# First convolution's thirteen groups in consecutive halves, 22 transfers a half, second convolution one half earlier, and an own order of work for the first six halves

## The chip, the cores and the metric

One core of a Trainium2 chip runs the whole program. The metric is device time of one execution in microseconds, as the median of several runs. Besides these runs there is one profiled execution, whose trace is read below. TensorE is called PE in the profile, VectorE DVE, ScalarE ACT, GpSimd POOL; SP is the queue that starts plain transfers.

## What is computed

```python
def reference(x, src, dst, W1, b1, W2, b2, weight, w_ih, w_hh, b_ih, b_hh):   # N = 50000 nodes, 12500 edges, 128 features
    # block 1: two graph convolutions with self loops, then sigmoid, residual, layer norm
    x = layernorm(x + sigmoid(gcn(gcn(x, W1, b1), W2, b2)))
    # block 2: four levels of a gated graph network, residual, layer norm
    h = x
    for l in range(4):
        m = h @ weight[l]
        agg = segment_sum(m[src], dst, N)
        h = gru(agg, h)          # r, z = sigmoid(...), n = tanh(i_n + r * h_n), h' = (1 - z) * n + z * h
    return layernorm(x + h + x)

def gcn(x, W, b):                # norm = dinv[src] * dinv[dst], edges and loops
    return segment_sum((x @ W)[src] * norm, dst, N) + b
```

Most nodes have no incoming edge. For them both convolutions and all four levels are dense work on their own row alone. The 12500 edges (sorted by target) need gathered rows as well.

## The kernel before

**Dense part.** The nodes are cut into D = 49 tiles of 1024 rows (128 partitions x 8). A loop variable `d` runs over *halves* 0 to 50. In half `d` the kernel does, for several tiles at once, one part each: layer norm of tile d+1 (`stats1`, `aggr`, then the reciprocal root, then `norm1`), the first layer and its sigmoid for tile d+2 (`turned`, `first_layer`, `sig`, `u`), levels 1 and 2 of tile d (steps (d,0) and (d,2)) and levels 3 and 4's steps for tile d-1 ((d,1) and (d,3)), and the last norm of older tiles (`residual`, `norm2`). A *step* is one gated update of 128x1024: PE `gate` three times (reset, new, update), ACT `reset` and `update` (sigmoids) and `tanh`, DVE `gates_in` (L1706), `moved` (L1715), `gated` (L1722), `new_state` (L1733). Each half has up to four steps. Where a half is given times below, it runs from the start of the reset sigmoid of its step (d,0) on ACT to that of the next half; these starts are read off ACT's timeline.

Halves 0 to KEPT = 36 come from one loop in each engine's program, halves 37 to 50 from a second loop with another order. In the first loop a half in `GROUPED` takes its order from `grouped_half(d)`, any other the order written out in the loop's body.

**First convolution.** The 98 blocks of 128 edges make NC = 13 groups of 8 blocks (the last has 2). `FIRST` maps a half to the group that is worked in it; ACT scales a group's gathered rows one half ahead (`messages`, `own_rows` with `k = hop1(d + 1)`). Before, `FIRST` is 7 to 12 and 14 to 20: half 13 lies in `GROUPED` but has no group of its own. The **second convolution** starts at `H2 = max(FIRST) + 2` = 22; its group i has part 0 in half H2 + 2i and parts 1 to 4 in the four halves after that.

**GpSimd's program.** The gathers of the first convolution are 392 indirect transfers in one fixed order (`transfers`, L741 and after): 98 scatters of records (L673), then for each group its source rows, its records and its own rows (L630). GpSimd issues 10 of them at the start and then, for each half, `EACH` = 21: five, then `norms(d + 1)`, then the other sixteen. `norms` (L636 to L641, four instructions) computes the reciprocal root of the variances that DVE's `aggr` (L1663) delivered and scales the means (`nmP`); ACT's `norm1` waits for that (`nmr_P`). For tiles 1 to 6 (`BY_TABLE`) GpSimd has no part in it: ACT takes a square root (`deviations_P`, with a table load before and after it) and DVE refines it (`variances_P`, `scales_P`). So GpSimd first waits for the other engines at `norms(7)`, which stands in half 6 behind 10 + 6 x 21 + 5 = 141 transfers.

**Edge part.** After the dense part 126 small units of 128x512 follow, 100 of them groups of edges for the four levels.

The lines that matter most:

```python
FIRST = {7 + i + (i + 1) // 7: i for i in range(NC)}
H2 = max(FIRST) + 2
...
EACH, AHEAD, START = 21, 5, 10
transfers(0, START)
for d in range(D + 2):
    at = START + d * EACH
    transfers(at, at + AHEAD)
    if d + 1 < D and d + 1 not in BY_TABLE:
        norms(d + 1)
    transfers(at + AHEAD, at + EACH)
```

Of the kernel before, what the change touches and what calls it, by code (L numbers as in the profile page):

```python
# [5 lines left out]
def gcn_resnorm_ggnn_resnorm(  # L6
# [99 lines left out]
        return sum(p < q for p in LAST)  # L106


    FIRST = {7 + i + (i + 1) // 7: i for i in range(NC)}
    H2 = max(FIRST) + 2  # L110

    GROUPED = range(min(FIRST), max(FIRST) + 1)
# [2 lines left out]
    def hop1(d):  # L115

        return FIRST.get(d)
# [7 lines left out]
    with ctx:  # L125
# [134 lines left out]
        lnG = Norm("G", agG[:, :, :], rsG[:, :], nmG[:, :])  # L260
        eps_P, rstd_P, nmr_P = sem("eps_ready_P"), sem("rstd_ready_P"), sem("nmr_ready_P")

        BY_TABLE = range(1, 7)
        sdP = sb("sdP", [P, 2 * JD])
        sd_P = sem("sd_ready_P")
        eps_G, rstd_G, nmr_G = sem("eps_ready_G"), sem("rstd_ready_G"), sem("nmr_ready_G")
# [360 lines left out]
        def _(pool):  # L627
# [95 lines left out]
            pool.wait_ge(s_cols, 1)  # L723
            pool.wait_ge(s_recinit, 16)
            pool.wait_ge(s_dinv, 1)
            EACH, AHEAD, START = 21, 5, 10
            transfers(0, START)
            for d in range(D + 2):

# [67 lines left out]
        def _(pe):  # L797
# [193 lines left out]
            for d in range(KEPT + 1):  # L991
# [27 lines left out]
                if 1 <= d <= D:  # L1019
                    h = hT[(d - 1) % 2]  # L1020
                    pe.wait_ge(h_ready, done(d - 1, 1))
                    reset(d, 1, h)
                    new(d, 1, h)
                if 1 <= d <= D:
                    if 2 <= d < KEPT + 2:
                        pe.wait_ge(v_ready, d - 1)
                    elif d + 1 < D:
                        pe.wait_ge(u_ready, d + 2)
                    else:
                        pe.wait_ge(e_ready[2], d - 1)  # L1030
                    back(MU, h, JD, t_filled[1])
                    update(d, 1, h)


# [205 lines left out]
        def _(act):  # L1240
# [151 lines left out]
            def grouped_half(d):  # L1392
                i, k = hop1(d), hop1(d + 1)
                if i is not None:
                    turned_messages(i)
                norm2(d - 4, 0)
                reset(d, 0)
                norm2(d - 4, 1)
                tanh(d, 0)
                if k is not None:  # L1400
                    messages(k, 0)
                update(d, 0)

                reset(d, 1)
                staged(d, 2)
                if k is not None:
                    own_rows(k, 0)
                tanh(d, 1)
                turned(d + 2)
                update(d, 1)  # L1410

                reset(d, 2)
                norm1(d + 1, 0)
                if k is not None:
                    messages(k, 1)
                staged(d, 1)
                update(d, 2)
                norm1(d + 1, 1)
                tanh(d, 2)

                x1(d + 1)
                reset(d, 3)
                sig(d + 2)
                tanh(d, 3)
                update(d, 3)
                staged(d, 3)
                if k is not None:
                    own_rows(k, 1)

            for d in range(KEPT + 1):  # L1430
                if d in GROUPED:
                    grouped_half(d)
                    continue
                even, odd = d < D, 1 <= d <= D

                i = hop2(d, 4)
                if i is not None:
                    second_states(i)
                i = hop2(d, 3)
                if i is not None:  # L1440
                    norm_g(i, 1)
                if even:
                    reset(d, 0)
                if 0 <= d - 4 < KEPT:
                    norm2(d - 4, 0)
                    norm2(d - 4, 1)
                if even:
                    update(d, 0)
                    tanh(d, 0)


                if odd:
                    reset(d, 1)
                i = hop2(d, 2)
                if i is not None:
                    norm_g(i, 0)
                if odd:
                    staged(d, 2)
                    tanh(d, 1)
                    update(d, 1)  # L1460


                if d + 1 in BY_TABLE:
                    deviations_P(d + 1)
                if d + 2 < D:
                    turned(d + 2)
                if even:
                    reset(d, 2)
                i = hop1(d + 1)
                if i is not None:  # L1470
                    messages(i, 0)
                if d + 1 < D:
                    norm1(d + 1, 0)
                if even:
                    staged(d, 1)
                k = hop2(d, 1)
                if k is not None:
                    second_gate(k)
                if even:
                    update(d, 2)  # L1480
                if i is not None:
                    messages(i, 1)
                if d + 1 < D:
                    norm1(d + 1, 1)
                if even:
                    tanh(d, 2)

                if d + 1 < D:
                    x1(d + 1)
                fourth = (d, 3) in STEP  # L1490
                if fourth:
                    reset(d, 3)
                if i is not None:
                    own_rows(i, 0)
                if d + 2 < D:
                    sig(d + 2)
                if fourth:
                    tanh(d, 3)
                    update(d, 3)
                if odd:  # L1500
                    staged(d, 3)
                if i is not None:
                    own_rows(i, 1)
# [114 lines left out]
        def _(dve):  # L1618
# [54 lines left out]

            def scales_P(c):

                dve.wait_ge(sd_P, c)
                dve.wait_ge(xn_ready, c)
                if c >= 5:
                    dve.wait_ge(o_ready, c - 4)
                n = 2 * JD if c >= 4 else JD  # L1680
                rs, of = rsP[:, 0:n], sdP[:, 0:n]
                chain(V.reciprocal(rs, of))
                chain(V.tensor_tensor(of, rs, rs, ALU.mult))
                chain(V.tensor_tensor(of, of, agP[:, 0:n, 1], ALU.mult))
                chain(V.tensor_scalar(of, of, -0.5, 1.5, ALU.mult, ALU.add))
                V.tensor_tensor(rs, rs, of, ALU.mult).then_inc(rstd_P, 1)
                dve.wait_ge(rstd_P, c + 1)
                V.scalar_tensor_tensor(out=nmP[:, 0:n], in0=agP[:, 0:n, 0], scalar=-1.0, in1=rs,
                                       op0=ALU.mult, op1=ALU.mult).then_inc(nmr_P, 1)
# [204 lines left out]
            def grouped_half(d):  # L1894
# [6 lines left out]
                residual(d - 2)  # L1901
                moved(d, 0)
                aggr(ln1, d + 1, JD, nmr_P, d + 1)
                gated(d, 0)

                gates_in(d, 1)
                new_state(d, 0)
                if k is not None:
                    zs_rows(k)
                dve.wait_ge(v_ready, d - 1)  # L1910
# [20 lines left out]
                new_state(d, 3)  # L1931
                u(d + 2)

            for d in range(KEPT + 1):
                even, odd = d < D, 1 <= d <= D
                if d in GROUPED:
                    grouped_half(d)
                    if d == max(FIRST) - 1:
                        tables()
                    continue  # L1940
# [250 lines left out]
```

## Time and profile before

| | |
|---|---|
| median of 3 runs | 2357.42 us (2357.38 to 2358.22) |
| the profiled execution | 2358.74 us, span 2356.8 us |
| PE, DVE, ACT, POOL busy | 93%, 85%, 71%, 56% of the span |
| dense part, to the reset sigmoid of step (49,1) | 1561.85 us after the span's start |
| half 11, half 13, half 21 | 35.20, 42.15, 29.63 us |

A busy time is that of a whole span, so it is an average over stages with different limits; the rows further down are therefore taken by halves.

### The profile page before, as it was taken

The page shows a single profiled execution, that of the slowest core. Times are in us where ns is not written, and L with a number is a line of the kernel's source. Part 1 is how long each engine was busy: PE and PEld are TensorE (multiplying, and loading weights), DVE is VectorE, ACT ScalarE, POOL GpSimd, SP SyncE. Part 2 cuts the span into 40 slices and gives each one's busy share as a digit, 9 for nine tenths or more (in the row PEclk, how much of TensorE's full clock was granted, in tenths as well). Part 3 has the DMA queues.
Part 4 walks back from the last instruction along what each step waited for, and adds up shares of the span by engine and source line. Part 5 has one row for each costly group of instructions (what it writes and reads, how often), then busy time and mean ns, then how long its engine had stood idle before and what let it go on. Part 6 is the DMA issues. An engine that isn't in the chain of part 4 may idle for free. (4 is left out here: it accounts for less than half of the span.)

```text
span 2356.8 us, 28748 instructions
## 1 busy us (share of the span) xinstructions
PE 2186.7 (93%) x8302; PEld 1196.5 (51%) x8302; DVE 2010.2 (85%) x4051; ACT 1684.4 (71%) x2574; POOL 1315.8 (56%) x1213
## 2 busy tenths in 40 slices
PE   6898999989999999999998999989999999988993
PEld 3444565546565555555554555444555545543441
DVE  4777899979999999999998888768788787789995
ACT  3778888878887888888887887845445445447664
POOL 4776788888831444444443333237627637647776
PEclk7999999999999999999999999989999999999997
DMA  4223546535544444444443343233223323254321
GB/s 127 99 95 133 173 143 197 181 121 199 178 134 165 155 144 156 148 159 154 161 161 137 141 150 138 97 118 100 84 84 106 88 85 113 83 165 123 98 79 53
DMA packets 220718, 307.94 MB, mean 131 GB/s; under 512 B 29476, under 2 KB 157210, under 8 KB 220306
## 3 DMA queue, kind: packets, MB, share of 16 engines
q1 hardware_dynamic: 187842, 255.66, 31.9%
q0 software_dynamic: 31360, 50.38, 7.8%
q8 instruction: 68, 1.11, 0.2%
q14 instruction: 88, 0.72, 0.1%
q10 hardware_dynamic: 1360, 0.07, 0.0%
HBM read 126.92 MB, written 180.36 MB: 130 GB/s over the span
## 5 line engine op out<-in xcount | busy, mean ns | idle before, releaser
L825 PE MATMUL pU<-hT,whT 128*128 128x512 f32 x1608 | 759.4, 606 | 42.9 <-ACT zS L1242 27.5
L825 PEld LDWEIGHTS pU<-hT,whT 128*128 128x128 f32 x1608 | 289.9, 193 | 343.8 <-issue 282.0
L1242 ACT ACTIVATE rS<-pU,brz 128x1024 f32<-128x1024 f32 (+2 forms) x309 | 288.9, 935 | 175.6 <-PE pU L1213 110.4
L1242 ACT ACTIVATE zS<-pU,brz 128x1024 f32<-128x1024 f32 (+2 forms) x309 | 286.3, 926 | 30.3 <-PE pU L825 16.7
L1706 DVE SCALAR_TENSOR_TENSOR rS<-pU,b,rS 128x1024 f32<-128x1024 f32 x183 | 233.2, 1274 | 73.1 <-PE pU L825 49.8
L636 POOL TENSOR_SCALAR rsP<-agP 128x16 f32<-128x16 f32 (+1 forms) x43 | 41.2, 959 | 422.4 <-DVE agP L1663 377.4
L825 PE MATMUL pU<-x1T,whT 128*128 128x512 f32 x588 | 273.0, 594 | 0.0
L1255 ACT ACTIVATE rS<-rS,b 128x1024 f32<-128x1024 f32 x183 | 209.5, 1145 | 57.9 <-DVE rS L1706 57.4
L1722 DVE TENSOR_TENSOR dS<-dS,zS 128x1024 f32<-128x1024 f32 x183 | 222.9, 1218 | 20.4 <-ACT zS L1242 7.6
L1597 ACT ACTIVATE rS<-rS,b 128x512 f32<-128x512 f32 (+1 forms) x126 | 90.0, 714 | 202.6 <-DVE rS L2144 162.4
L1733 DVE TENSOR_TENSOR hT<-dS,rS 128x1024 f32<-128x1024 f32 x183 | 223.4, 1221 | 3.4
L1715 DVE TENSOR_TENSOR dS<-hT,rS 128x1024 f32<-128x1024 f32 x134 | 162.8, 1215 | 54.8 <-ACT rS L1255 53.5
L807 PEld LDWEIGHTS pM<-ident,hT 128*128 128x128 f32 x1368 | 159.2, 142 | 98.4 <-issue 54.6
L807 PE MATMUL pM<-ident,hT 128*128 128x128 f32 x1368 | 180.6, 276 | 20.0 <-DVE hT L1733 7.5
L1309 ACT ACTIVATE xn<-z,nmP,rsP 128x128 f32<-128x128 f32 x392 | 160.7, 484 | 49.3 <-POOL nmP L641 46.6
L1326 ACT ACTIVATE stg<-pM 128x1024 f32<-128x1024 f32 x135 | 136.7, 1013 | 51.3 <-PE pM L807 51.3
L2139 DVE SCALAR_TENSOR_TENSOR rS<-pU,b,rS 128x512 f32<-128x512 f32 (+1 forms) x126 | 93.0, 738 | 88.2 <-PE pU L1220 85.8
L825 PEld LDWEIGHTS pU<-x1T,whT 128*128 128x128 f32 x588 | 102.7, 191 | 84.2 <-issue 83.5
L673 POOL DMA_INDIRECT rec<-recrow,scatI x98 | 109.0, 1112 | 32.1 <-issue 28.9
L630 POOL DMA_INDIRECT hE<-in_x_dram,dstI x98 | 109.9, 1122 | 29.5 <-issue 29.5
L630 POOL DMA_INDIRECT hE<-in_x_dram,srcI x98 | 107.5, 1097 | 29.4 <-issue 29.4
L639 POOL TENSOR_TENSOR rsP<-rsP,mhalf 128x16 f32<-128x16 f32 (+1 forms) x43 | 123.9, 2882 | 0.0
(250 smaller groups left out, 4505.2 us busy)
## 6 DMA issues: line engine op xcount, KB each, us to landing
tx<-stg SPq DMA_DIRECT2D x147, 512.0 KB, 3.0
xr<-in_x_dram SPq DMA_DIRECT2D x49, 512.0 KB, 3.6
tx<-xn SPq DMA_DIRECT2D x49, 512.0 KB, 3.5
xf<-tx SPq DMA_DIRECT2D x36, 512.0 KB, 4.6
out_dram<-vO SPq DMA_DIRECT2D x36, 512.0 KB, 5.4
tx<-stg SPq DMA_DIRECT2D x72, 256.0 KB, 2.2
xr<-tx SPq DMA_DIRECT2D x26, 256.0 KB, 2.8
xd_d<-hE SPq DMA_DIRECT2D x12, 512.0 KB, 7.4
```

What stands on the lines that cost most here:

```text
L630: nc.gpsimd.indirect_dma_start(out=buf[:, to + j, :], out_offset=None, in_=table, in_offset=bass.IndirectOffsetOnAxis(ap=ix[:, t + j:t + j ...
L639: nc.gpsimd.tensor_tensor(rs[:, c0:c1], rs[:, c0:c1], mhalf[:, c0:c1], ALU.pow).then_inc(rstd_ready, 1)
L807: ins = nc.tensor.transpose(to[:, j * P:(j + 1) * P], cols[:, j * P:(j + 1) * P], ident[:, :])
L825: ins = nc.tensor.matmul(to[:, b * 512:(b + 1) * 512], whT[:, c * P:(c + 1) * P], h[:, b * 512:(b + 1) * 512], start=True, stop=True)
L1242: return nc.scalar.activation(to, of, ACT.Sigmoid, bias=bias)
L1255: nc.scalar.activation(rS[a][:, :], rS[a][:, :], ACT.Tanh, bias=b3[:, 0, 2:3]).then_inc(tanh_ready, 1)
L1309: ins = nc.scalar.activation(xn[:, j, :], z1[:, j, :], ACT.Identity, scale=ln1.rs[:, j:j + 1], bias=ln1.nm[:, j:j + 1])
L1326: nc.scalar.activation(flat(stg[n % 2][:, :, :]), of[:, :], ACT.Identity).then_inc(e_ready[k - 1], 1)
L1706: V.scalar_tensor_tensor(out=rS[n % 2][:, :], in0=U[1 - n % 2][:, :], scalar=b3[:, 1, 2:3], in1=rS[n % 2][:, :], op0=ALU.add, op1=ALU.mult ...
L1715: V.tensor_tensor(dS[:, :], (x1T if k == 0 else hT[e % 2])[:, :], rS[n % 2][:, :], ALU.subtract).then_inc(diff_ready, 1)
L1722: V.tensor_tensor(dS[:, :], dS[:, :], zS[n % 2][:, :], ALU.mult).then_inc(gated_ready, 1)
L1733: V.tensor_tensor(hT[e % 2][:, :], dS[:, :], rS[n % 2][:, :], ALU.add).then_inc(h_ready, 1)
```

## The change

The groups of the first convolution lie in halves 7 to 19 without a gap; `H2` becomes 21, and `GROUPED` is 7 to 19. GpSimd issues 22 transfers a half, so `norms(7)` stands behind 147 of them. Halves 0 to 5 get an order of their own on ACT and DVE (`first_half`), and PE issues `new(d, 1)` after the transposes of `back(MU, h, ...)` in them. `BY_TABLE` is written as a list whose members are still 1 to 6, so the lines that ask for it in `grouped_half` and `scales_P` do what they did.

```diff
-    FIRST = {7 + i + (i + 1) // 7: i for i in range(NC)}
+    FIRST = {7 + i: i for i in range(NC)}
...
-        BY_TABLE = range(1, 7)
+        BY_TABLE = [c for c in range(1, max(FIRST) + 1) if c <= min(FIRST) - 1 or c - 1 in GROUPED and hop1(c - 1) is None]
...
-            EACH, AHEAD, START = 21, 5, 10
+            EACH, AHEAD, START = 22, 5, 10
... PE, ordinary halves
                     reset(d, 1, h)
-                    new(d, 1, h)
-                if 1 <= d <= D:
+                    if d >= min(FIRST) - 1:
+                        new(d, 1, h)
...
                     back(MU, h, JD, t_filled[1])
+                    if d < min(FIRST) - 1:
+                        new(d, 1, h)
                     update(d, 1, h)
... ACT
+            def first_half(d):
+                reset(d, 0)
+                if d >= 4:
+                    norm2(d - 4, 0)
+                    norm2(d - 4, 1)
+                tanh(d, 0)
+                update(d, 0)
+                if d:
+                    reset(d, 1)
+                    staged(d, 2)
+                deviations_P(d + 1)
+                if d:
+                    update(d, 1)
+                    tanh(d, 1)
+                turned(d + 2)
+                reset(d, 2)
...
+                norm1(d + 1, 0)
+                staged(d, 1)
+                update(d, 2)
...
+                norm1(d + 1, 1)
+                tanh(d, 2)
+                x1(d + 1)
... (then reset, sig, tanh, update, staged of step (d,3), as before)
             for d in range(KEPT + 1):
+                if d < min(FIRST) - 1:
+                    first_half(d)
+                    continue
... DVE
+            def first_half(d):
+                if d == 0:
+                    u(1)
+                gates_in(d, 0)
+                stats1(d + 1)
+                if d >= 2:
+                    residual(d - 2)
+                aggr(ln1, d + 1, JD, nmr_P, d + 1)
+                variances_P(d + 1)
+                moved(d, 0)
+                gated(d, 0)
+                new_state(d, 0)
+                if d:
+                    gates_in(d, 1)
+                scales_P(d + 1)
+                if d:
+                    moved(d, 1)
+                    gated(d, 1)
+                    new_state(d, 1)
... (then the statistics of ln2 and steps (d,2) and (d,3), as before)
```

## Rows read from the trace of the kernel before

**Rows 1.** The page: GpSimd's busy tenths in 40 slices; one of its groups.
```profile
POOL 4776788888831444444443333237627637647776
L673 POOL DMA_INDIRECT rec<-recrow,scatI x98 | 109.0, 1112 | 32.1 <-issue 28.9
```

**Rows 2.** GpSimd's waits, 40 to 690 us: total us, times, longest.
```profile
POOL rsP L636 <- DVE agP L1663: 17.1, 1, 17.1
```

**Rows 3.** Timeline of GpSimd around norms(7): start, duration us, [idle before <-releaser].
```profile
243.72 1.15 POOL L636 TENSOR_SCALAR rsP<-agP 128x16 f32<-128x16 f32 x1 [17.05 <-DVE agP L1663]
248.20 0.23 POOL L641 TENSOR_TENSOR nmP<-nmP,rsP 128x16 f32<-128x16 f32 x1
```

**Rows 4.** Halves by window: length, busy us (instructions) of PE, PEld, DVE, ACT, POOL, clock, DMA.
```profile
134.47:168.31 33.84, 30.99 (x109) 16.13 (x110) 27.08 (x58) 24.91 (x29) 26.84 (x23) 0.95 0.29 94
409.42:444.62 35.20, 34.28 (x157) 21.08 (x156) 33.20 (x63) 30.29 (x53) 28.71 (x26) 1.00 0.53 174
476.57:518.72 42.15, 34.36 (x120) 18.55 (x119) 28.81 (x54) 30.26 (x52) 34.14 (x31) 0.88 0.44 146
657.15:691.19 34.04, 34.04 (x157) 21.01 (x156) 33.10 (x63) 30.30 (x53) 11.28 (x11) 1.00 0.50 167
691.19:724.04 32.85, 32.51 (x149) 19.98 (x148) 31.55 (x62) 26.18 (x40) 4.52 (x4) 1.00 0.43 148
724.04:754.29 30.25, 29.02 (x110) 15.50 (x109) 28.09 (x63) 23.48 (x31) 4.51 (x4) 1.00 0.37 128
754.29:783.92 29.63, 29.38 (x109) 15.47 (x110) 26.06 (x52) 24.98 (x34) 16.86 (x15) 1.00 0.46 151
783.92:813.44 29.52, 29.52 (x117) 16.39 (x118) 27.67 (x52) 24.90 (x35) 10.53 (x9) 1.00 0.46 156
813.44:1213.85 400.41, 396.17 (x1562) 218.38 (x1563) 387.36 (x839) 351.81 (x503) 170.26 (x130) 1.00 0.45 153
1213.85:1243.16 29.31, 29.27 (x113) 15.85 (x112) 27.45 (x52) 26.26 (x39) 12.74 (x11) 1.00 0.44 153
1243.16:1561.85 318.69, 291.38 (x1157) 160.99 (x1158) 260.32 (x493) 250.27 (x347) 96.26 (x94) 0.99 0.38 135
```

**Rows 5.** Timeline of ACT in halves 11 and 13: its waits for nmP.
```profile
425.88 1.65 ACT L1309 ACTIVATE xn<-z,nmP,rsP 128x128 f32<-128x128 f32 x4 [1.87 <-POOL nmP L641]
...
497.10 1.65 ACT L1309 ACTIVATE xn<-z,nmP,rsP 128x128 f32<-128x128 f32 x4 [6.35 <-POOL nmP L641]
```

**Rows 6.** Timeline of GpSimd: ends of norms(8), then norms(12) whole, ends of norms(13), norms(18).
```profile
284.09 1.01 POOL L641 TENSOR_TENSOR nmP<-nmP,rsP 128x16 f32<-128x16 f32 x1
...
419.17 0.94 POOL L630 DMA_INDIRECT hE<-in_x_dram,srcI  x1 [0.30 <-issue]
420.19 0.76 POOL L636 TENSOR_SCALAR rsP<-agP 128x16 f32<-128x16 f32 x1
...
421.26 2.94 POOL L639 TENSOR_TENSOR rsP<-rsP,mhalf 128x16 f32<-128x16 f32 x1
424.27 1.57 POOL L641 TENSOR_TENSOR nmP<-nmP,rsP 128x16 f32<-128x16 f32 x1
...
459.46 1.57 POOL L641 TENSOR_TENSOR nmP<-nmP,rsP 128x16 f32<-128x16 f32 x1
...
636.82 1.57 POOL L641 TENSOR_TENSOR nmP<-nmP,rsP 128x16 f32<-128x16 f32 x1
```

**Rows 7.** Timeline of DVE in half 11, beside norms(12).
```profile
419.60 1.22 DVE L1733 TENSOR_TENSOR hT<-dS,rS 128x1024 f32<-128x1024 f32 x1
...
421.87 1.63 DVE L1654 BATCH_NORM_STATS2 st<-vO 128x6 f32<-128x128 f32 x8
423.42 1.21 DVE L1843 TENSOR_TENSOR zD<-zD,recrow 128x1024 f32<-128x1024 f32 x1
424.55 1.22 DVE L1715 TENSOR_TENSOR dS<-hT,rS 128x1024 f32<-128x1024 f32 x1
425.68 1.21 DVE L1827 TENSOR_TENSOR mT<-agg,pG 128x1024 f32<-128x1024 f32 x1
```

More of the change, by code:

```diff
@@ L1407, in grouped_half @@
                     own_rows(k, 0)
+                if d + 1 in BY_TABLE:
+                    deviations_P(d + 1)
                 tanh(d, 1)
@@ L1428, in grouped_half @@
                     own_rows(k, 1)
+            def first_half(d):
[8 more added lines that the diff above has]
+                    staged(d, 2)
+                deviations_P(d + 1)
+                if d:
[3 more added lines that the diff above has]
+                reset(d, 2)
+                k = hop1(d + 1)
+                if k is not None:
+                    messages(k, 0)
+                norm1(d + 1, 0)
+                staged(d, 1)
+                update(d, 2)
+                if k is not None:
+                    messages(k, 1)
+                norm1(d + 1, 1)
+                tanh(d, 2)
+                x1(d + 1)
+                if d:
+                    reset(d, 3)
+                if k is not None:
+                    own_rows(k, 0)
+                sig(d + 2)
+                if d:
+                    tanh(d, 3)
+                    update(d, 3)
+                    staged(d, 3)
+                if k is not None:
+                    own_rows(k, 1)
             for d in range(KEPT + 1):
+                if d < min(FIRST) - 1:
+                    first_half(d)
+                    continue
                 if d in GROUPED:
@@ L1674, in scales_P @@
             def scales_P(c):
-                dve.wait_ge(sd_P, c)
+                dve.wait_ge(sd_P, BY_TABLE.index(c) + 1)
                 dve.wait_ge(xn_ready, c)
@@ L1903, in grouped_half @@
                 aggr(ln1, d + 1, JD, nmr_P, d + 1)
+                if d + 1 in BY_TABLE:
+                    variances_P(d + 1)
                 gated(d, 0)
@@ L1907, in grouped_half @@
                 new_state(d, 0)
+                if d + 1 in BY_TABLE:
+                    scales_P(d + 1)
                 if k is not None:
@@ L1932, in grouped_half @@
                 u(d + 2)
+            def first_half(d):
[6 more added lines that the diff above has]
+                aggr(ln1, d + 1, JD, nmr_P, d + 1)
+                variances_P(d + 1)
+                moved(d, 0)
+                gated(d, 0)
+                new_state(d, 0)
+                if d:
+                    gates_in(d, 1)
+                scales_P(d + 1)
+                if d:
+                    moved(d, 1)
+                    gated(d, 1)
+                    new_state(d, 1)
+                if d >= 2:
+                    dve.wait_ge(v_ready, d - 1)
+                    stats(ln2, d - 2, vO[(d - 2) % 3], 0, JD, JD)
+                gates_in(d, 2)
+                moved(d, 2)
+                gated(d, 2)
+                if d >= 2:
+                    aggr(ln2, d - 2, JD, nmr_P, d + 2)
+                if d:
+                    gates_in(d, 3)
+                new_state(d, 2)
+                if d:
+                    moved(d, 3)
+                    gated(d, 3)
+                    new_state(d, 3)
+                u(d + 2)
             for d in range(KEPT + 1):
                 even, odd = d < D, 1 <= d <= D
+                if d < min(FIRST) - 1:
+                    first_half(d)
+                    continue
                 if d in GROUPED:
```

## The prediction

> **What bounds the kernel now.** The page gives PE 93% of the span and GpSimd 56%, but GpSimd's busy tenths stand at 7 and 8 from about 60 to 690 us and fall after that [rows 1]. So the second view is GpSimd's waits in that stretch: it waited for another engine once, 17.1 us ahead of norms(7); the other entries of that view are 0.3 us of issue ahead of each transfer [rows 2, 3]. From 243.72 us until its last transfer, about 666 us, GpSimd is one unbroken queue: 251 transfers and twelve norms. The third view, by halves, shows what this does to the others: half 11 takes 35.20 us with GpSimd active and half 18, a full group too but with GpSimd's last transfers soon over, 34.04 us with PE busy all the time [rows 4]. In half 11 ACT waits 1.87 us for GpSimd's means ahead of norm1, in half 13 it waits 6.35 us, and that half takes 42.15 us though it holds no group of the first convolution [rows 5, 4]. The ends of norms(12) and norms(13) are 425.84 and 461.03, 35.19 us apart, as long as the half [rows 6]. So from half 7 to half 17 GpSimd's queue paces most halves, and the halves before them end in its 17.05 us of idling.
>
> **The change, part by part**, against the profiled execution (span 2356.8 us; 2358.74 us with what lies around it, 1.3 us above the median of 2357.42, to which I carry the difference over).
>
> *First six halves.* Half 3 takes 33.84 us with PE busy 30.99 at a clock of 0.95; half 21, in which GpSimd does the norm and there is no group, 29.63 [rows 4]. The new orders take the square root's two table loads and the refinement of its result off the place where PE stood waiting for them; PE's new(d,1) moves behind one transpose of eight blocks and is wanted by DVE only later. I put a new half near 30 us: 3 to 4 us less in each of halves 1 to 5, some 15 in all (bounds: 0, if the orders change nothing, and 5 x 4.2 = 21, if all become half 21). But the halves that follow see only what GpSimd lets through. Its 141 transfers ahead of norms(7) were issued by 243.72 - 17.05 = 226.67 us. Six more cost between 6 x 1.24 (0.94 + 0.30, an undisturbed one [rows 6]) and 6 x 1.41 (that is (109.0 + 28.9) / 98 [rows 1]): 234.1 to 235.2 us. A transfer's surplus of up to 0.17 us comes from DVE, which in faster halves works 12% denser; that adds up to 147 x 0.17 x 0.12 = 3 us. I take 236.0. DVE would be ready for norms(7) at 243.72 less what the six halves gained, so any gain above 7.7 us gives the same: norms(7) starts 7.7 us earlier and is over at 240.7 (its 4.7 us kept [rows 3]). The rest of the gain turns into waiting of ACT in half 6.
>
> *EACH = 22.* From the end of norms(7), 248.43, to that of norms(8), 285.10, it was 36.67 us with 21 transfers [rows 3, 6]; with 22 I take 37.5 (between 36.7 and 36.67 + 1.41 = 38.1). So norms(8) ends at 278.2, 6.9 us earlier. From there on main loop and GpSimd are locked to each other as in half 11, and the question is what one transfer more costs in a locked half. The lower row is 0, the upper 1.41 us. The step that decides is the last multiply of norms, 424.27 to 425.84: alone it takes 0.23 [rows 3], here it takes 1.57 and ends 0.07 after DVE's L1715 [rows 6, 7]. So GpSimd stands still behind DVE's operations on two SBUF inputs; the same shows at 420.19, where a step that needs some 0.28 takes 0.76 and ends behind L1733. Laid out for 22: the last transfer begins at 420.41, meets L1733 until 420.82 and ends at 421.66; the two small steps end at 422.35; the power, 2.94 us, at 425.26 (DVE does its statistics, L1654, at its start, which delayed no GpSimd step that I found); the multiply begins at 425.34, still within L1715, and ends at 425.84. That is the same end as before: the transfer goes into a wait that is there already. So I take 0, and all that hangs on this end repeats, 35.19 us a half. From norms(8) to norms(18) it was 638.39 - 285.10 = 353.29 us, including half 13; now 10 x 35.19 = 351.9: 1.4 us less.
>
> *The gap closed.* Norms(18), in half 17, ends at 278.2 + 351.9 = 630.1. Half 18 began 657.15 - 638.39 = 18.76 us after it, and so it will. But one group more is done by then. Before, halves 18, 19 and 20 took 34.04, 32.85 and 30.25; now half 18 has the content of 19, 19 that of 20, and 20 that of 21: 32.85, 30.25, 29.63, together 4.4 us less [rows 4]. Half 21 begins at 741.6 instead of 754.29: 12.7 us earlier (6.9 + 1.4 + 4.4).
> The transfers must still land in time. Tightest are the last own rows of group 11, second in half 17's portion: three transfers ahead of norms(18), so some 7 us into the half (norms(12) began 10.8 us into half 11 [rows 4, 6]), and ACT reads them after the half's second reset. That may hold ACT for some 2 us, but ahead of norm1, for which it waits until 16.4 us into the half: cost 0, and 2 us once if that cover is gone. SP's copy of these rows waits in the half as well, with the stores of levels behind it; nobody reads those in that half.
>
> *Second convolution a half up.* SP's loads and stores of it, GpSimd's `second_rows`, and the parts on PE, ACT and DVE all move by one half together. Halves 21 to 36 took 29.52 + 400.41 + 29.31 + 29.63 = 488.87. Now 21 is like 22, 22 to 34 are like 23 to 35, 35 is a full one (400.41 / 13 = 30.8, the ones with even parts a little less: 30.5) and 36 one with the odd parts that leaves the loop, about 29.7: 490.1, so 1.3 us more. Halves 37 to 48, 318.69 us, lose half of a light group at their end, about 1.3 us; their pairs only swap places, and the halves around the change of loops, 37 and 38, may come out 2 us either way. Sum 0, bounds -3 and +3. The edge part keeps its content: 0.
>
> Sum: -12.7, so **2357.42 - 12.7 = 2344.7 us**.
>
> **The rivals.**
> (A) *Each transfer is paid in full.* If DVE's order shifts against GpSimd's so that the multiply no longer waits, a locked half costs 1.24 more: 10 x 1.24 = 12.4, and the sum is -0.3: 2357.1. For it: in norms(7) the multiply had no wait, 0.23 us [rows 3]. Against it: norms(12) and norms(13) end with the same 1.57, and DVE's work ahead of the norm hangs on the half's start, which hangs on the norm before.
> (B) *The norm falls behind one more DVE operation: slower.* If the multiply begins after L1827 has ended (426.89), it meets the next one on two SBUF inputs, L1722; of L1715's length that ends near 428.1, 2.2 us later. That needs it 1.5 us later than laid out, so one more disturbed transfer in every half. Then 11 x 2.2 = 24.2 on the sum: +11.5, 2368.9 us.
> (C) *GpSimd comes to norms(7) later, or the first halves gain little.* With no gain norms(7) starts where it did, and 7.7 us are gone: -5.0, 2352.4. The table loads stay, which speaks for it; but a gain under 7.7 needs a half like half 3 to recover less than 1.6 us of the 4.2 that it stands above half 21.
> (D) *The power takes DVE's port.* In the trace, DVE's L1843 starts at 423.42 within the power's 421.26 to 424.20 and takes its usual 1.21 us [rows 6, 7]; so GpSimd doesn't hold DVE up. If it did, the power, now ending at 425.26, would put off L1715 to there, and the multiply to about 426.6: 0.75 us a half, 8 in all, 2353.
> The Trainium skill's SBUF — State Buffer, "SBUF: two separate sides", says that whichever of the two starts first keeps the shared port pair for its whole instruction and that the other blocks fully. By that the time would be that of (D). The trace agrees for GpSimd behind DVE (1.57 us for 0.23) and not for DVE behind GpSimd (1.21 us throughout).
>
> **How the numbers follow.** Forecast 0.68; (A) 0.15, (B) 0.08, (C) 0.07, (D) 0.02. About 0.2%, 4.7 us, is about what a measurement of this kernel can tell from no change: faster is below 2352.7, slower above 2362.1. Low end: GpSimd 2 us earlier at norms(7) (234.1), 0.8 in the first interval, 3 in the second convolution: 2339. High end takes in (A) and 2 us of its own spread: 2359. Faster: 0.65 of the forecast's 0.68, half of (C), a little of (A) and (D): 0.70. Slower: (B) and 0.02 of (A): 0.10. Same: 0.20.
>
> **What the new profile would show.** GpSimd's wait ahead of norms(7) gone, norms(7) starting near 236 us, and ACT waiting 8 us or more for nmP in half 6. Halves 1 to 5 near 30 us, without PE at a clock of 0.95. The ends of norms(8) to norms(18) 35.2 us apart (36.4 by A, 37.4 by B), the last multiply near 0.5 us instead of 1.57. No half near 42 us. Half 21 beginning at 742 us. The prediction is wrong if the spacing is above 36, if norms(7) starts after 240, or if halves 21 to 48 differ by more than 3 us in sum.

## The result, and the profile after

| | before | after |
|---|---|---|
| median | 2357.4 us (2355.49 to 2358.22, 4 runs) | 2340.32 us (2339.19 to 2345.4, 4 runs) |
| ratio to before, 95% interval | | 0.9933 [0.9916, 0.995] |
| the profiled execution, its span | 2358.74, 2356.8 us | 2339.31, 2337.5 us |

The change makes the kernel 17 us faster, 4.4 us below the forecast of 2344.7 and inside its range. From the page after, GpSimd's busy tenths, which answer to [rows 1]:

```profile
POOL 4777887887614444434433342277127637547776
```

The slices of 7 and 8 end one slice earlier. The halves after, by window (length, busy us and instructions of PE, PEld, DVE, ACT, POOL, clock, DMA); they answer to [rows 4] and are halves 2, 6, 11, 13, 18, 19, 20, then 22 to 36 and 37 to 48:

```profile
95.41:125.57 30.16, 29.31 (x109) 15.40 (x110) 27.24 (x58) 24.46 (x30) 23.45 (x22) 1.00 0.31 106
216.06:258.32 42.26, 36.51 (x135) 20.25 (x136) 28.89 (x54) 31.87 (x56) 34.03 (x31) 0.92 0.42 137
397.53:432.71 35.18, 34.26 (x157) 21.07 (x156) 33.18 (x63) 30.27 (x52) 28.38 (x27) 1.00 0.54 176
467.89:503.07 35.18, 34.26 (x157) 21.07 (x156) 33.19 (x63) 30.28 (x53) 28.38 (x27) 1.00 0.55 176
643.78:676.28 32.50, 32.50 (x149) 19.97 (x148) 31.56 (x62) 26.25 (x40) 4.53 (x4) 1.00 0.44 149
676.28:706.54 30.26, 29.03 (x110) 15.51 (x109) 28.10 (x63) 23.48 (x32) 4.51 (x4) 1.00 0.36 128
706.54:736.17 29.63, 29.37 (x109) 15.47 (x110) 26.06 (x52) 24.98 (x34) 16.86 (x15) 1.00 0.44 151
...
765.69:1226.89 461.20, 456.44 (x1797) 251.37 (x1798) 446.02 (x966) 405.31 (x581) 195.79 (x150) 1.00 0.46 154
1226.89:1542.96 316.07, 288.90 (x1143) 159.12 (x1144) 254.73 (x467) 248.52 (x343) 106.14 (x105) 0.99 0.37 133
```

Four things stand in these rows. A first half takes 30.16 us, and PE's granted clock in it is full. Half 6 takes 42.26. Half 13, 42.15 before, is now as long as half 11, and half 11 is as long as before although GpSimd issues one transfer more in it. Halves 18 to 20 have become 32.50, 30.26 and 29.63.

For the comparison with the experiments I divided every trace at the same places, the starts of the reset sigmoid of step (d,0), read off ACT's timeline. The start of half 0 itself moved between 37.7 and 42.9 us from one kernel to the next, for a reason that I found in none of the kernels (41.71 before and 40.06 after, 1.65 of the 19.3 us between the two spans), so the columns are lengths of stretches and leave it out:

| us | halves 0 to 5 | half 6 | 7 to 17 | 18 to 20 | 21 to 48 | edge part |
|---|---|---|---|---|---|---|
| before | 193.5 | 35.0 | 386.9 | 97.1 | 807.6 | 795.0 |
| after | 176.0 | 42.3 | 385.5 | 92.4 | 806.8 | 794.5 |
| 1 old first order | 193.4 | 35.0 | 385.4 | 92.4 | 807.8 | 794.3 |
| 2 first order alone | 177.7 | 35.0 | 386.2 | 97.1 | 807.6 | 794.1 |
| 3 EACH 21 | 177.5 | 35.0 | 474.8 | 92.4 | 809.1 | 795.4 |
| 4 EACH 23 | 177.9 | 46.0 | 431.7 | 92.4 | 807.2 | 795.3 |
| 5 second convolution late | 177.8 | 41.6 | 385.5 | 92.4 | 806.2 | 794.6 |
| 6 seventh norm by table | 177.9 | 38.0 | 385.5 | 92.4 | 804.7 | 792.6 |
| 7 swap in before | 195.5 | 35.0 | 376.7 | 97.1 | 806.5 | 793.9 |
| 8 swap in after | 177.8 | 41.9 | 397.9 | 92.4 | 805.3 | 794.8 |
| 9 table and swap | 176.0 | 38.0 | 395.5 | 92.4 | 807.1 | 794.0 |
| 10 first order, gap, swap | 177.6 | 35.0 | 376.9 | 97.1 | 806.5 | 794.5 |
| 11 more norms by table | 177.6 | 38.4 | 387.6 | 92.4 | 805.4 | 794.9 |

So after against before: 17.5 us gained in halves 0 to 5 (some 16 in most other kernels with the same order, whose half 0 is less short), 7.2 given back in half 6, 1.5 and 4.7 gained in halves 7 to 17 and 18 to 20, and some 1.2 in all behind that, which is less than these stretches differ from kernel to kernel.

The given-back part is a wait of ACT. Timeline of GpSimd after, around norms(7), and of ACT behind it (start, duration us, [idle before <-releaser]); the first rows answer to [rows 3]:

```profile
230.30 1.13 POOL L630 DMA_INDIRECT hE<-in_x_dram,srcI  x1 [0.30 <-issue]
231.51 0.57 POOL L636 TENSOR_SCALAR rsP<-agP 128x16 f32<-128x16 f32 x1
...
236.31 0.23 POOL L641 TENSOR_TENSOR nmP<-nmP,rsP 128x16 f32<-128x16 f32 x1
```

```profile
236.57 1.65 ACT L1311 ACTIVATE xn<-z,nmP,rsP 128x128 f32<-128x128 f32 x4 [4.28 <-POOL nmP L641]
...
246.87 1.02 ACT L1320 ACTIVATE x1T<-pM 128x1024 f32<-128x1024 f32 x1 [3.00 <-PE pM L801]
```

GpSimd's 17.05 us of idling are gone; norms(7) begins straight behind a transfer, and ACT waits for it. PE waits for ACT in turn, 5.39 us, and the granted clock then goes to its lower level, 1.2 GHz, from 239.25 to 246.08. Timeline of PE after:

```profile
231.18 3.70 PE L825 MATMUL pU<-hT,whT 128*128 128x512 f32 x8
240.27 3.75 PE L825 MATMUL pU<-hT,whT 128*128 128x512 f32 x4 [5.39 <-ACT zS L1244]
```

Eight multiplications take 3.70 us ahead of the wait, four take 3.75 behind it. Experiment 10 has the same half with no such wait (its window stands there): PE is busy 33.66 us in it, here 36.51. ACT, which PE's slower work holds up again at 246.87, waits 4.28 + 3.00 = 7.28 us in these two places; experiment 10 has neither wait, and half 6 is 7.24 us longer than there.

### The profile page after: what moved, and what is told of

It reads as the page before. It is cut to its first block and busy times, and to the rows that moved or that the text cites. A ratio compares the mean times of both kernels' runs of the same rounds, so it can differ in the third digit from the quotient of the medians.

```text
span 2337.5 us, 28748 instructions
## 1 busy us (share of the span) xinstructions
PE 2178.4 (93%) x8302; PEld 1193.1 (51%) x8302; DVE 2011.4 (86%) x4051; ACT 1683.0 (72%) x2574; POOL 1298.7 (56%) x1213
## 5 line engine op out<-in xcount | busy, mean ns | idle before, releaser
L825 PE MATMUL pU<-hT,whT 128*128 128x512 f32 x1608 | 752.3, 602 | 37.5 <-ACT zS L1244 29.4
L636 POOL TENSOR_SCALAR rsP<-agP 128x16 f32<-128x16 f32 (+1 forms) x43 | 35.7, 830 | 407.7 <-DVE agP L1712 376.1
L1771 DVE TENSOR_TENSOR dS<-dS,zS 128x1024 f32<-128x1024 f32 x183 | 223.0, 1219 | 20.9 <-ACT zS L1244 7.6
L1782 DVE TENSOR_TENSOR hT<-dS,rS 128x1024 f32<-128x1024 f32 x183 | 223.4, 1221 | 3.6
L1764 DVE TENSOR_TENSOR dS<-hT,rS 128x1024 f32<-128x1024 f32 x134 | 163.0, 1217 | 55.8 <-ACT rS L1257 54.6
L630 POOL DMA_INDIRECT recS<-rec,srcI x98 | 108.5, 1107 | 29.2 <-issue 29.2
```

Source lines behind the costliest of these rows:

```text
L630: nc.gpsimd.indirect_dma_start(out=buf[:, to + j, :], out_offset=None, in_=table, in_offset=bass.IndirectOffsetOnAxis(ap=ix[:, t + j:t + j ...
L825: ins = nc.tensor.matmul(to[:, b * 512:(b + 1) * 512], whT[:, c * P:(c + 1) * P], h[:, b * 512:(b + 1) * 512], start=True, stop=True)
L1764: V.tensor_tensor(dS[:, :], (x1T if k == 0 else hT[e % 2])[:, :], rS[n % 2][:, :], ALU.subtract).then_inc(diff_ready, 1)
L1771: V.tensor_tensor(dS[:, :], dS[:, :], zS[n % 2][:, :], ALU.mult).then_inc(gated_ready, 1)
L1782: V.tensor_tensor(hT[e % 2][:, :], dS[:, :], rS[n % 2][:, :], ALU.add).then_inc(h_ready, 1)
```

## The experiments

The theory: GpSimd's program is one queue; from norms(7) to its last transfer it sets the time of the halves, through the end of `norms`, and one transfer more in a half fell into a wait that the last multiply of `norms` already had. The chief rivals were (A), every transfer is paid, (B), the norm falls behind one more DVE operation, and that the first halves' own order carries all of the gain.

**1. The change without the first halves' order.**

```diff
-                if d < min(FIRST) - 1:
-                    first_half(d)
-                    continue
...
-                    if d >= min(FIRST) - 1:
-                        new(d, 1, h)
+                    new(d, 1, h)
```

> Gap closed, 22 transfers a half, second convolution a half up, but the first six halves in their old order. Theory (GpSimd's queue sets halves 6 to 17, and a 22nd transfer in a locked half is free): halves 1 to 5 again near 33.8 us, norms(7) starts where it did in the kernel before, near 243.7, after some 9 us of waiting; norms(8) to norms(18) stay 35.18 apart; half 21 begins near 748 (before 754.3, after 736.2), in all about 2350 us. Rival 1 (the first halves' gain is swallowed, the closed gap brings everything): 2340. Rival 2 (the new first halves bring everything): 2357.

Measured: 2350.51 us, ratio 0.9964 [0.9951, 0.9976], as expected. GpSimd reaches norms(7) first again and waits there for DVE (timeline of GpSimd):

```profile
242.41 1.15 POOL L636 TENSOR_SCALAR rsP<-agP 128x16 f32<-128x16 f32 x1 [7.29 <-DVE agP L1706]
```

The wait is 7.29 us instead of 17.05: six transfers more ahead of it. Half 6 is back at 35.0 us, and halves 7 to 20 keep the whole gain of the closed gap, 6.2 us. Halves 8 to 17 take 35.18 us each with 22 transfers, with the old first halves as with the new.

**2. The kernel before with the first halves' order alone** (gap and `EACH = 21` stay).

> The kernel before with nothing but the new order of the first six halves: gap in half 13, 21 transfers a half, second convolution from half 22. Theory: norms(7) then stands behind 141 transfers, which end near 222.5, and DVE is ready for it near 224.5, so it starts there, 19 us earlier than before and 7 us earlier than in the changed kernel, and everything after is shifted by that: half 21 near 735.5, in all about 2338.5 us, the same as the whole change. Rival (the gains add up, 12 us from the first halves and 5 from the gap): 2345. In half 6 ACT should wait under 1 us for nmP (changed kernel: 4.3).

Measured: 2340.4 us, ratio 0.9918 [0.9901, 0.9934]. That is the time of the whole change. Timeline of GpSimd:

```profile
227.74 1.15 POOL L636 TENSOR_SCALAR rsP<-agP 128x16 f32<-128x16 f32 x1 [3.53 <-DVE agP L1712]
```

With 141 transfers GpSimd is there 3.53 us before DVE, so nobody waits for it, and half 6 takes 35.0. So the parts don't add: the closed gap is worth 7.7 us by itself (experiment 1), the new order 17.9, and both together 17. Closing the gap needs the 22nd transfer (experiment 3), this puts six more ahead of norms(7), and with fast first halves these six are in the path: 7.2 us of half 6, against 5.5 gained in halves 7 to 20.

**3. The change with `EACH = 21`, and 4. with `EACH = 23`.**

> The changed kernel with 21 transfers a half. Theory: norms(7) starts near 224.5, 7 us earlier; but groups follow each other every half and need 24 transfers each, so from half 12 on ACT waits for rows or records ahead of its norm, and in halves 12 to 17 the spacing rises from 35.2 to about 38 us; in all 2345 to 2354. Rival (the transfers' number doesn't matter, the queue is only a matter of norms(7)): 2333.

> The changed kernel with 23 transfers a half. Theory: norms(7) starts 6 transfers later, near 239.5. In the locked halves the 23rd transfer no longer goes into the last multiply's wait: the power begins 14.1 us into the half, where DVE is in zD_scaled and L1764, is held up there, and the norm ends 18.7 to 20 us into the half instead of 16.4, so halves 8 to 15 take 37.4 to 38.7 us; in all about 2370. Rival (a transfer is always free while the main loop waits): 35.2 us a half, 2348. Rival (a transfer always costs its 1.25): 36.4 us a half, 2360.

Measured in one execution each: 2427.5 and 2394.24 us. The first missed what was expected by more than 70 us, and the second got the direction, but its mechanism only in part. Experiment 3: halves 8 to 12 take 35.2 to 35.4 us, then 13 to 17 take 50.09, 51.19, 51.70, 54.11 and 57.99. Waits of GpSimd and of ACT from 400 to 660 us (total us, times, longest):

```profile
POOL rsP L636 <- DVE agP L1712: 51.5, 3, 18.7
```

```profile
ACT hE L1279 <- DMA hE<-in_x_dram,dstI: 58.1, 5, 17.2
ACT hE L1279 <- DMA recS<-rec,srcI: 12.2, 1, 12.2
```

A group takes 24 transfers and 21 are issued in a half, so the queue falls behind its groups by three a half (with 22 by two, and there ACT waits for rows only once, 1.0 us), until the last transfers of the next half's group stand behind `norms`. Then ACT, in order, waits for them; GpSimd can issue them only behind the norm, and the norm waits for DVE, whose variances come early in the following half only. Each of the two now waits for the other in turn, and the wait is added to a half instead of lying beside it. In experiment 4 GpSimd is ahead of its groups and meets another end: its buffers. Waits of GpSimd from 260 to 400 us:

```profile
POOL hE L630 <- ACT hE L1279: 17.7, 4, 7.0
```

It waits up to 7.0 us, with all later transfers and the norm behind, until ACT has worked off the rows that the next transfer would overwrite; halves 6 to 10 take 41 to 46 us. After that halves 11 to 16 alternate between some 35.2 and 37.5 to 40.4 us; in 12, 14 and 16 the norm ends 18.7 to 19.9 us into the half, which was expected of all of them. So 22 is the one value of the three for which the queue neither starves the groups nor runs into its own buffers, and the "free" transfer isn't a slope but a ledge: one less costs 87 us, one more 54.

**5. The change with the second convolution where it stood before.**

```diff
-    H2 = max(FIRST) + 2
+    H2 = max(FIRST) + 3
```

> The changed kernel with the second convolution from half 22, as in the kernel before, all else as changed. By the traces moving it up cost 1.85 us in halves 21 to 36 and gave back 2.6 in halves 37 to 48: so halves 21 to 36 near 488.9, halves 37 to 48 near 318.7, and about 2341 in all. Rival (the move carries a part of the gain): 2345 or more.

Measured: 2340.04 us, ratio 0.9925 [0.9907, 0.9943], the same as the change. Halves 21 to 36 take 488.5 us here and 490.7 in the change, halves 37 to 48 take 317.6 and 316.1: what the shift adds in the one loop it gives back in the other.

**6. The change with the norm of tile 7 by ACT's square root** (`BY_TABLE = range(1, 8)`).

> The changed kernel with the root of tile 7 on ACT and DVE too, so that GpSimd's first norm is norms(8), behind 169 transfers. Theory: GpSimd issues these without a break, norms(8) starts near 262.5 and ends near 267 instead of 273.2; half 6 no longer waits for GpSimd and takes 35 to 37 us instead of 42.3; all later halves begin 5 to 6.5 us earlier, in all 2334 to 2335.5. Rival (half 6 pays the two table loads in full and the lock comes later all the same): 2340.

Measured: 2335.32 us, ratio 0.9899 [0.9883, 0.9916], the time that was expected, but not in the way that was expected. Half 6 takes 38.0 us instead of 42.3: ACT works 34.5 us in it rather than 31.9 and waits for nobody's means. So the wait ahead of norm1, with what follows from it, costs at least these 4.3 us; of the 3.0 us still above 35.0, ACT's two table loads and the root take 2.8 (2 x 1.28 + 0.22). But norms(8) began at 268.04 us instead of near 262.5, since GpSimd waited 3.33 us for ACT on the way (until 244.83), and half 7 began at 258.73, no earlier than the 258.32 of the change: half 0 began 2.8 us later and halves 0 to 5 took 1.9 us more. What makes up for that are some 4 us behind half 21, where nothing was changed; they are not explained, and that the time fits is luck in this part.

**7 to 10. DVE's own(k) ahead of moved(d,1)**, in the halves with a group, to take the multiply's wait away: 7 in the kernel before, 8 in the change, 9 in experiment 6, 10 in experiment 2.

```diff
-                moved(d, 1)
                 if k is not None:
                     own(k)
+                moved(d, 1)
                 gated(d, 1)
```

Both operations are of the same length, but `own` reads its product from PSUM and so has one input in SBUF, where `moved` has two.

> The kernel before with one swap in grouped halves on DVE: the sum with an operand in PSUM (own, L1827) ahead of moved(d,1) (L1715), instead of behind it. Theory (the norm's last multiply stands still behind DVE's operations on two SBUF inputs): the multiply then begins behind zD_scaled, while DVE works on own, and takes about 0.3 us instead of 1.57; the norm ends 15.3 us into a half instead of 16.4, and halves 8 to 11 come down from 35.18 to 34.1, where PE is the bound. Rival (the 1.57 us are the multiply's own, or contention with something else): halves 8 to 11 stay at 35.2.

> The changed kernel with DVE's own(k) ahead of moved(d,1) in the halves with a group (the edit that gave the kernel before 1.13 us in each of its locked halves, 35.18 to 34.05). Theory: the 22nd transfer is free only because the last multiply of norms used to wait behind moved(d,1); the edit takes that wait away, so it gains little or nothing here. The norm then ends near 16.1 us into the half instead of 15.3, and the steady state of 35.18 is left: halves 8 to 17 in the cycle of about 34.9, 39.3 and 34.05 of the kernel with a seventh norm on the table and the same edit, mean 36.1, that is 0.9 x 10 = 9 us more than the changed kernel: 2346 to 2352. Rival 1: the norm ends 16.1 us into every half, halves 8 to 17 at 34.87 throughout, 10 x 0.31 = 3 us less: 2336 to 2338. Rival 2: the transfer was free for another reason, and the edit gains as in the kernel before, 10 x 1.1: 2328 to 2330.

> As e6_table7, with DVE's own ahead of moved(d,1) in grouped halves as well. Theory: the last multiply begins 15.9 us into a locked half, while DVE is in own, and ends 0.3 us earlier than behind moved: locked halves 34.9 instead of 35.2, some 3 us in ten of them: 2331 to 2332.5. Rival (the swap brings 1.1 us a half, as it did with 21 transfers): 2323. Rival (nothing): 2335.

> The kernel before with the new order of the first six halves and with DVE's own ahead of moved(d,1) in grouped halves; gap, 21 transfers and the second convolution's place as before. Theory: with 21 transfers the last multiply begins 14.8 us into the half, behind zD_scaled and ahead of moved, so the norm ends 15.3 us into it and halves 8 to 11, 16 and 17 are bound by PE at 34.05; the two gains add up (8 us from the swap, 17 from the first halves): 2332. Rival (the swap brings GpSimd out of step again, as with 22 transfers): 2345 or more.

| | without the swap | with it | |
|---|---|---|---|
| before | 2358.25 | 2345.52 (7, one execution) | -12.7 |
| experiment 2, 21 transfers | 2340.4 | 2329.78 (10), ratio 0.9883 [0.9867, 0.99] | -10.6 |
| the change, 22 transfers | 2340.32 | 2354.11 (8), ratio 0.9999 [0.9984, 1.0014] | +13.8 |
| experiment 6, 22 transfers | 2335.32 | 2349.81 (9), ratio 0.9969 [0.9955, 0.9983] | +14.5 |

In 7, halves 8 to 11 fall from 35.18 to 34.05 us, as was laid out. Its GpSimd and DVE, half 11:

```profile
417.03 2.94 POOL L639 TENSOR_TENSOR rsP<-rsP,mhalf 128x16 f32<-128x16 f32 x1
420.04 0.44 POOL L641 TENSOR_TENSOR nmP<-nmP,rsP 128x16 f32<-128x16 f32 x1
```

```profile
419.19 1.21 DVE L1843 TENSOR_TENSOR zD<-zD,recrow 128x1024 f32<-128x1024 f32 x1
420.31 1.22 DVE L1827 TENSOR_TENSOR mT<-agg,pG 128x1024 f32<-128x1024 f32 x1
421.44 1.23 DVE L1715 TENSOR_TENSOR dS<-hT,rS 128x1024 f32<-128x1024 f32 x1
```

The multiply now waits for L1843 only, which ends at 420.40, and runs on beside L1827; before it took 1.57 us and ended behind L1715 [rows 6, 7]. So the wait that the prediction named is real, and 1.13 us a half hang on it. In 10 the same holds (halves 8 to 11 at 34.05), half 6 has no wait, and that kernel is faster than the kernel before and than the change (the intervals, up to 0.99 and from 0.9916, don't meet). By window, its halves 6, 11 and 13 (columns as above):

```profile
216.77:251.79 35.02, 33.66 (x135) 18.56 (x136) 28.92 (x54) 31.77 (x56) 27.36 (x26) 1.00 0.51 166
387.55:421.60 34.05, 34.05 (x157) 21.03 (x156) 33.18 (x63) 30.29 (x53) 27.56 (x26) 1.00 0.55 180
453.54:492.58 39.04, 33.84 (x120) 18.18 (x119) 28.81 (x54) 30.27 (x52) 31.34 (x30) 0.91 0.48 158
```

In half 11 PE is busy all the time; the gap in half 13 still costs some 5 us.

8 and 9 have the 22nd transfer in the place of that wait, and there the swap costs time; from 9, the first of the two, I had expected a gain; from 8 then a loss of 6 to 12 us, and it was 13.8. Halves 8, 9 and 10 of experiment 8, by window, then GpSimd's power of half 8, its power and multiply of half 9, and DVE beside these two:

```profile
293.28:328.15 34.87, 34.26 (x157) 21.08 (x156) 33.27 (x63) 30.28 (x52) 28.38 (x26) 1.00 0.55 182
328.15:367.48 39.33, 35.95 (x157) 21.88 (x156) 33.27 (x63) 30.27 (x53) 31.93 (x29) 0.96 0.50 161
367.48:401.52 34.04, 34.04 (x157) 21.02 (x156) 33.23 (x63) 30.28 (x52) 27.54 (x26) 1.00 0.55 180
```

```profile
306.15 2.94 POOL L639 TENSOR_TENSOR rsP<-rsP,mhalf 128x16 f32<-128x16 f32 x1
...
342.26 3.89 POOL L639 TENSOR_TENSOR rsP<-rsP,mhalf 128x16 f32<-128x16 f32 x1
346.23 0.79 POOL L641 TENSOR_TENSOR nmP<-nmP,rsP 128x16 f32<-128x16 f32 x1
```

```profile
342.14 1.21 DVE L1892 TENSOR_TENSOR zD<-zD,recrow 128x1024 f32<-128x1024 f32 x1
...
344.40 1.22 DVE L1764 TENSOR_TENSOR dS<-hT,rS 128x1024 f32<-128x1024 f32 x1
345.72 1.23 DVE L1771 TENSOR_TENSOR dS<-dS,zS 128x1024 f32<-128x1024 f32 x1
```

In half 8 the norm ends 16.10 us into the half, 0.31 earlier than in the change, and the half takes 34.87. But the swap has also put L1764 (`moved`) one operation later, to where the first transfer behind the norm begins. GpSimd and DVE:

```profile
309.54 2.15 POOL L630 DMA_INDIRECT hE<-in_x_dram,dstI  x1 [0.16 <-issue]
```

```profile
309.52 1.22 DVE L1764 TENSOR_TENSOR dS<-hT,rS 128x1024 f32<-128x1024 f32 x1
```

The transfer begins 0.02 us behind L1764 and takes 2.15 us; in the change it begins when L1764 has ended (414.11 against 413.86 in half 11) and takes 1.07. The queue is one transfer back from there on. In half 9 the norm begins 13.52 us into the half instead of 12.28, the power begins 0.12 us behind the start of L1892 and takes 3.89 us instead of 2.94, and the multiply waits for L1771: the norm ends 18.87 into the half, 2.5 us later than in the change (16.41), half of it through the transfers, half through the norm. The half takes 39.33, with a granted clock of 0.96. In all seven halves of 8 and 9 whose norm ends 16.1 us into them (8, 11 and 16; 8, 11, 14 and 17) this transfer takes 2.14 or 2.15 us. Halves 8 to 17 come to 364.3 us (397.9 less half 7's 33.6) against 351.8 in the change. So the swap frees the multiply and holds up the transfer behind it instead. This is the mechanism of rival (B), the norm behind one more DVE operation by way of one more disturbed transfer.

The ten executions of 8 range from 2351.84 to 2363.71 us, the five of 9 from 2343.95 to 2355.11. The traces are of the fastest of each; they show losses of 12.4 and 10.0 us in halves 7 to 17, and what the others lose beyond that is not shown.

**11. Tiles 7, 10, 13 and 16 by table** (`BY_TABLE = [1, 2, 3, 4, 5, 6, 7, 10, 13, 16]` in the change).

> As e6_table7 (root of tile 7 on ACT and DVE), and the roots of tiles 10, 13 and 16 too. Theory: each such half spares GpSimd a norm of 4.1 us, which its queue, 1.1 us a half longer than PE's 34.05, uses up in some four halves; so halves 8 to 17 are near 34.1, those with a table near 35: 2327 to 2331. Rival (out of step, GpSimd's norms fall behind DVE's operations or its transfers behind ACT's buffers, as with 23 transfers): 2336 or more.

Measured: 2338.48 us, ratio 0.9927 [0.991, 0.9943]; not what the theory said, and by the medians some 3 us more than with tile 7 alone (the intervals just overlap). Its halves 11, 12 and 13 by window, 12 being the one with the table:

```profile
393.65:428.82 35.17, 34.25 (x157) 21.08 (x156) 33.17 (x63) 30.28 (x52) 28.67 (x26) 1.00 0.53 174
428.82:465.90 37.08, 34.48 (x157) 20.95 (x156) 34.53 (x70) 34.17 (x57) 29.44 (x26) 1.00 0.53 173
465.90:499.92 34.02, 34.02 (x157) 21.00 (x156) 33.09 (x63) 30.27 (x53) 27.84 (x25) 1.00 0.54 178
```

The half after a table half runs at PE's own 34.02 us, since GpSimd is ahead, but the table half itself takes 37.08, with ACT busy 34.17 and DVE 34.53. The three together take 106.27 us against 3 x 35.18 = 105.54. ACT's timeline has three table loads of 1.28 us and the root of 0.22 in it, about the 3.9 us by which ACT works more. I had given the table half no price of its own in a full half.

## Why the prediction came out as it did

**First halves.** Forecast: near 30 us each, at a full clock, the gain over 7.7 us turning into ACT's wait. Measured: 30.16 in halves 2 to 5, clock 1.00. Right, and experiment 2 confirms that the rest of the gain is lost in half 6: there it isn't lost, with six transfers less.

**norms(7): the term that was mis-sized.** Forecast 236.0 us, bounds 234.1 to 238; it began at 231.51, outside them, and this is the main part of the 4.4 us by which the forecast was too high. (In the profiled execution the forecast is 6.7 us too high, 2344.7 + 1.3 against 2339.31, and 4.2 of that are there at the end of norms(7).) I had taken the first 141 transfers at their old pace and added up to 3 us because faster halves put more DVE work beside them. Between the end of GpSimd's first norm and norms(7) lie, after, 202.16 us for 147 transfers, 1.375 each; before, without the idling, 196.93 for 141, 1.397 each. So a transfer took less time instead of more: 3.0 us less over 141, another 0.4 from an earlier start, and 8.3 us for the six new ones where 9.3 were put down (236.0 - 226.67).

DVE did become denser (27.24 us of work in 30.16 after, 27.08 in 33.84 before), but a transfer is held up almost only where it begins within an operation of DVE on two SBUF inputs (L1715, L1722, L1733; after, L1764, L1771, L1782). Added up transfer by transfer, the time above an undisturbed one (0.97 us for a scatter, 0.94 for a gather) is 16.2 us for the 141 before and 13.9 for the 147 after, and all but 0.5 us of either falls on such transfers. They became more, 70 instead of 62, but they begin later in the operation and lose 0.19 us each instead of 0.25. The experiments repeat it: 1.37 to 1.39 us a transfer with the new order (2, 3, 4, 5, 8, 10), 1.40 and 1.41 with the old (1, 7). One execution doesn't place norms(7) exactly, though: with the same queue ahead, it began at 232.47 us in experiment 5 and at 234.50 in 8. Transfers of half 2 before and of half 2 after, by line (durations in ns, least/median/most, then first and last start):

```profile
L673 POOL DMA_INDIRECT rec<-recrow,scatI x23: 971/972/2044, 100.9 to 133.2; - x23
```

```profile
L673 POOL DMA_INDIRECT rec<-recrow,scatI x22: 971/972/1530, 95.7 to 124.3; - x22
```

The median is the undisturbed one in both; the worst fell from 2.04 to 1.53 us with DVE's new order. The density of DVE is thus the step that failed: put down as up to 3 us more, it came with less.

**First interval.** norms(7) took 5.03 us and ended at 236.54; norms(8) ended at 273.23, 36.69 later (forecast 37.5, bounds 36.7 to 38.1). It was 36.67 with 21 transfers, so here too the 22nd cost nothing, and the 0.8 us put down for it were too much.

**The 22nd transfer at no cost.** Forecast: the last transfer takes the time in which the multiply used to wait, and a half keeps 35.19 us. Timeline of GpSimd after, half 11, and of DVE; they answer to [rows 6, 7]:

```profile
404.31 1.00 POOL L630 DMA_INDIRECT recS<-rec,srcI  x1 [0.30 <-issue]
405.62 1.36 POOL L630 DMA_INDIRECT recS<-rec,srcI  x1 [0.30 <-issue]
...
408.52 1.21 POOL L630 DMA_INDIRECT recS<-rec,srcI  x1 [0.30 <-issue]
409.80 0.28 POOL L636 TENSOR_SCALAR rsP<-agP 128x16 f32<-128x16 f32 x1
410.16 0.26 POOL L637 TENSOR_SCALAR nmP<-agP 128x16 f32<-128x16 f32 x1
410.39 2.94 POOL L639 TENSOR_TENSOR rsP<-rsP,mhalf 128x16 f32<-128x16 f32 x1
413.41 0.54 POOL L641 TENSOR_TENSOR nmP<-nmP,rsP 128x16 f32<-128x16 f32 x1
```

```profile
403.28 1.21 DVE L1764 TENSOR_TENSOR dS<-x1T,rS 128x1024 f32<-128x1024 f32 x1
...
404.97 1.19 DVE L1771 TENSOR_TENSOR dS<-dS,zS 128x1024 f32<-128x1024 f32 x1
...
407.70 1.22 DVE L1782 TENSOR_TENSOR hT<-dS,rS 128x1024 f32<-128x1024 f32 x1
...
411.52 1.21 DVE L1892 TENSOR_TENSOR zD<-zD,recrow 128x1024 f32<-128x1024 f32 x1
412.64 1.22 DVE L1764 TENSOR_TENSOR dS<-hT,rS 128x1024 f32<-128x1024 f32 x1
```

The transfer took 1.21 us (1.25 laid out), the multiply 0.54 ("near 0.5"), the norm as a whole 4.15 us instead of 5.65, and it ends at 413.95, 0.09 behind L1764 (412.64 + 1.22) and 16.4 us into the half as before. Halves 8 to 17 take 351.8 us (385.5 less half 7's 33.68), forecast 351.9. That disposes of (A) and (B) for this kernel. Experiments 8 and 9 show how narrow the alignment is on which it rests, and (B) was a rival of the right kind: one transfer that begins just behind an operation of DVE on two SBUF inputs is enough.

**The gap.** Forecast: half 18 begins 18.76 us behind norms(18), then 32.85, 30.25, 29.63. Measured 18.77 (625.01 to 643.78), then 32.50, 30.26, 29.63. Half 21 began at 736.17 against 741.6: 4.2 us from the end of norms(7) (236.54 against 240.7), 0.8 of the first interval and 0.35 of half 18.

**Second convolution, halves 21 to 48.** Forecast 0 in sum, bounds 3 each way; measured 490.72 and 316.07, together 0.8 us less than before. Experiment 5 shows the part to be worth nothing that can be measured.

**ACT's wait in half 6.** Forecast 8 us or more, measured 4.28, because norms(7) came 4.5 us earlier than forecast.

**(C)** fell with norms(7) at 231.51. **(D)**: L1892 begins at 411.52, inside the power's 410.39 to 413.33, and takes its usual 1.21 us, so GpSimd doesn't hold up DVE. The other direction holds: in experiment 8 a power that begins 0.12 us behind L1892 takes 0.95 us more. The Trainium skill's SBUF — State Buffer, "SBUF: two separate sides", gives the shared port pair to whichever of the two starts first, for its whole instruction; by these rows that is so where DVE is first and not where GpSimd is.

What the prediction left out is that the closed gap brings nothing beside the new first halves: its sum ended at the change as a whole and priced no part without the others. The medians of the whole and of experiment 2 differ by 0.1 us; the intervals, 0.9916 to 0.995 and 0.9901 to 0.9934, exclude a gain of more than some 4 us by it, but not a smaller one.

## What to carry to other kernels

An engine whose program is one fixed queue is to be costed as a queue: find where it stands still, count what stands ahead of each result that others wait for, and look at the head and at the steady part separately, because a unit added to the steady part is also added to the head. A unit may be free where it falls into a wait that is there already, but then a second edit that takes this wait away loses its gain, or more: the same swap was worth -12.7 and -10.6 us with 21 transfers, +13.8 and +14.5 with 22 (the first of the four in one execution). Where two engines are locked to each other, test the neighbours on both sides (here 21 and 23) before leaning on the value in between.

## What the hardware showed that I had not expected

An indirect transfer's own time on GpSimd stretches behind DVE's operations on two SBUF inputs in the same way as an arithmetic step's does. In the rows of half 11 above, transfers that begin while L1764, L1771 and L1782 are under way (ends 404.49, 406.16, 408.92) end at 405.31, 406.98 and 409.73, 0.81 to 0.82 us behind those ends each time; undisturbed they take 0.94. The transfer of experiment 8 that begins 0.02 us behind L1764 takes 2.15. An operation of DVE that begins behind GpSimd's step doesn't lengthen it: the power above takes 2.94 us with L1892 beginning 1.13 us into it. Why the transfer waits, and for which of its accesses, no run here tells.

PE's full clock was lost through waits that began on GpSimd: 5.39 us without work in half 6, and the granted clock was at 1.2 GHz from 239.25 to 246.08. The halves of experiment 3 with their long waits show a mean granted clock of 0.79 to 0.86, against 1.00 in the locked ones.
